# Scattering routed token rows: two tiles per half at the end of an attention stage, six batches instead of five, row bound in a register, row mix unrolled

**Profiler page.** How to read it: one execution, slowest core, us unless ns; L and a number is a source line. 1 busy time by engine, 2 the same in 40 slices (tenths; PEclk the granted TensorE clock), 3 DMA queues, 4 the chain that set the end, 5 groups by cost and what they waited for, 6 DMA issues and landing times. The chain is left out here.

```text
span 1031.0 us, 30258 instructions
## 1 busy us (share of the span) xinstructions
PE 905.7 (88%) x11572; PEld 696.8 (68%) x11593; DVE 839.5 (81%) x2240; ACT 677.4 (66%) x1740; POOL 576.2 (56%) x736
## 2 busy tenths in 40 slices
PE   8999999999999981399968999988888999967775
PEld 5888889988888871166636888864446877733332
DVE  5989988878899987056747999987997999969887
ACT  5888874357777750055436888877876787856653
POOL 6444401343437767522238888814564478768884
PEclk9999999999999995699989999998999999979998
DMA  8770000000000001355511111100000000000000
GB/s 225 159 290 2 3 2 1 2 2 2 3 5 31 28 32 50 99 162 158 158 48 33 35 31 33 26 3 1 2 2 2 3 1 3 3 1 16 22 21 26
DMA packets 60528, 44.44 MB, mean 43 GB/s; under 512 B 15196, under 2 KB 55781, under 8 KB 59366
## 3 DMA queue, kind: packets, MB, share of 16 engines
q1 hardware_dynamic: 55718, 34.09, 11.4%
q0 software_dynamic: 4096, 8.34, 2.8%
q10 hardware_dynamic: 576, 0.13, 0.1%
HBM read 23.73 MB, written 18.87 MB: 41 GB/s over the span
## 5 line engine op out<-in xcount | busy, mean ns | idle before, releaser
L2105 DVE TENSOR_REDUCE rowmax<-ps 128x16 f32<-128x1024 f32 x128 | 155.4, 1214 | 26.0 <-PE ps L729 25.1
L2111 DVE TENSOR_TENSOR sm<-ps,rowmax 128x512 f32<-128x512 f32 x256 | 164.9, 686 | 3.4
L1136 ACT ACTIVATE pr<-ps 128x512 f32<-128x512 f32 x256 | 139.0, 595 | 43.7 <-PE ps L798 38.4
L798 PE MATMUL ps<-cst,sm 128*128 128x128 f32 x1024 | 140.2, 278 | 11.1 <-DVE sm L2111 9.0
L756 PE MATMUL ps<-vbd,pr 128*64 128x18 f32 x4096 | 141.8, 212 | 1.3 <-issue 0.8
L756 PEld LDWEIGHTS ps<-vbd,pr 128*64 128x64 f32 x4096 | 134.1, 138 | 6.0 <-ACT pr L1136 1.6
L798 PEld LDWEIGHTS ps<-cst,sm 128*128 128x128 f32 x1024 | 112.9, 141 | 26.1 <-issue 18.5
L1523 POOL TENSOR_SCALAR xn<-x_sb,mv_all,rstd_all 128x128 f32<-128x128 f32 x122 | 97.8, 802 | 35.6 <-PE ps L693 28.4
L1016 ACT ACTIVATE qbd<-ps,bqp,cst 128x128 f32<-128x128 f32 x256 | 104.8, 464 | 5.7 <-PE ps L709 1.8
L1311 POOL DMA_INDIRECT big<-expert_out,row_g x64 | 68.9, 1077 | 38.4 <-DMA expert_out<-xn_all 22.8
L1327 POOL DMA_INDIRECT slots<-xn_all,row_s x64 | 65.1, 1017 | 32.8 <-DVE sm L2111 16.5
(11 more groups left out here) (322 smaller groups left out, 2345.7 us busy)
## 6 DMA issues: line engine op xcount, KB each, us to landing
slots<-hT SPq DMA_DIRECT2D x8, 1024.0 KB, 12.1
sm<-slots SPq DMA_DIRECT2D x32, 256.0 KB, 3.2
expert_out<-xn_all SPq DMA_DIRECT2D x16, 256.0 KB, 3.0
ew<-in_L_ffn_w SPq DMA_DIRECT2D x24, 128.0 KB, 2.6
out<-x_sb SPq DMA_DIRECT2D x32, 64.0 KB, 1.5
slots<-xn_all,row_s POOLq DMA_INDIRECT x64
big<-expert_out,row_g POOLq DMA_INDIRECT x64, 2.7
x_sb<-in_x SPq DMA_DIRECT2D x1, 512.0 KB, 4.5
```

Source lines behind the costliest of these rows:

```text
L798: last = nc.tensor.transpose(turned[b][:, r * P:(r + 1) * P], sm[x][:, c:c + P], ident)
L1136: nc.scalar.activation(pr[y][:, b, :], turned[b], ACT.Exp, scale=SCALE).then_inc(p_ready[y], 1)
L2105: v.tensor_reduce(row3, sc, AX.X, ALU.max).then_inc(rowmax_ready[x], 1)
L2111: v.tensor_tensor(sm[x][:, :].rearrange("p (r g k) -> p r g k", r=RG, k=S)[:, part], sc[:, part], row3[:, part].unsqueeze(3).broadcast_to( ...
```

**Timings so far.**

| what | value |
|---|---|
| three runs | 1029.19, 1030.95, 1032.35 us |
| profiled execution | 1032.81 us, span 1031.0 us |
| busy share: PE, DVE, ACT, POOL | 88%, 81%, 66%, 56% |
| scatters (L1327) | 64, mean 1017 ns, 305.3 to 424.7 us |
| gathers (L1311) | 64, mean 1077 ns |
| row mix (L2163) | 32, 400.0 to 412.1 us |
| PE, 400.0 to 425.7 us | 0.00 us busy |
| granted clock there | 0.50 |

**Task.**

```python
x = x + tanh(g_xattn[1]) * L1_xattn(ctx, layernorm(x), ctx, mask, ...)
x = x + tanh(g_ffn[1]) * L1_ffn(layernorm(x), router_w, router_b, w1, w2, w3)
x = x + tanh(g_xattn[2]) * L2_xattn(layernorm(x), ctx, ctx, ...)

def L1_ffn(x, ...):                       # 4096 tokens, E = 8, K = 2, cap = 1024
    scores = x_flat @ router_w + router_b
    top_scores, assign = top_k(scores, 2)
    gates = softmax(top_scores)
    onehot = one_hot(assign, 8)
    pos = cumsum(cumsum(onehot, 0), 1)    # the place of a token in its expert: a running count over all tokens
    mask = onehot * (pos < cap)
    grouped = rows of x put at (expert, pos)
    h = gelu((grouped @ w2) * (grouped @ w1))
    eo = h @ w3
    out = eo[expert, pos], or x itself where the expert had no room
    return sum over the two choices of out * gate
```

**Modification.** Halves 29 to 34 of the second attention scatter two tiles each (four transfers) instead of one, so that eight tiles are left for after the last half instead of fourteen. The last ten tiles are routed in batches of 4, 3 and 3 instead of 5 and 5. The bound of the row numbers is put in a register once instead of being given as a number with every scatter and gather. The scatters after the last half wait once per batch instead of twice per transfer. VectorE's loop that adds the dropped rows (the row mix) is written out.

```diff
--- before.py
+++ after.py
@@ -55,7 +55,7 @@
     return SIDE_STEPS * m + n
 
 
-BATCHES = ((0, 8), (8, 16), (16, 22), (22, 27), (27, 32))
+BATCHES = ((0, 8), (8, 16), (16, 22), (22, 26), (26, 29), (29, 32))
 ROUTE = 6
 GROUP, GROUPS = 4, T // 4
 
@@ -1297,6 +1297,8 @@
             nc.gpsimd.tensor_tensor(rstd_all[:, 0:FIRST], mv_all[:, :].rearrange("p (t c) -> p c t", c=2)[:, 1, 0:FIRST],
                                     neg_half.broadcast_to([P, FIRST]), ALU.pow).then_inc(pool_prep, 1)
 
+            last_slot = nc.gpsimd.to_reg(SLOTS - 1)
+
             def rstd(k, i, s):
                 t = i * NS + s
                 pool.wait_ge(mv_ready[s], IT * k + i + 1)
@@ -1310,7 +1312,7 @@
                 t = i * NS + s
                 nc.gpsimd.indirect_dma_start(
                     got[i % 2][s][:, k, :], None, eo_d, bass.IndirectOffsetOnAxis(ap=row_g[:, k, t:t + 1].bitcast(U32), axis=0),
-                    bounds_check=SLOTS - 1, oob_is_err=False).then_inc(got_in[i % 2][s], 16)
+                    bounds_check=last_slot, oob_is_err=False).then_inc(got_in[i % 2][s], 16)
 
             def rstd_early(u, n):
                 pool.wait_ge(early_eps[u % NS], n)
@@ -1319,22 +1321,25 @@
             def mixed_rstd(s, i):
                 rstd_early(i * NS + s, EARLY + i + 1)
 
-            def scatter(b, u, c):
+            def scatter(b, u, c, t=None):
                 if u == 0 and c == 0:
                     pool.wait_ge(settled, 16 * 15)
-                pool.wait_ge(rows_placed, b + 1)
-                pool.wait_ge(xn_kept[u % NS], u // NS + 1)
+                if t is not None:
+                    pool.wait_ge(rows_placed, b + 1)
+                    pool.wait_ge(xn_kept[u % NS], u // NS + 1)
                 nc.gpsimd.indirect_dma_start(
                     slots_d[c], bass.IndirectOffsetOnAxis(ap=row_s[:, c, u:u + 1].bitcast(U32), axis=0),
-                    xn_all[:, u * D:(u + 1) * D], None, bounds_check=SLOTS - 1, oob_is_err=False).then_inc(sent, 16)
+                    xn_all[:, u * D:(u + 1) * D], None, bounds_check=last_slot, oob_is_err=False).then_inc(sent, 16)
 
             def scattered(t):
 
 
-                u = t - (BATCHES[0][1] - 1 + ROUTE + 4)
-                if not 0 <= u < T or t >= T + 3:
-                    return None
-                return next(b for b, (first, end) in enumerate(BATCHES) if first <= u < end), u
+                first = BATCHES[0][1] - 1 + ROUTE + 4
+                pairs = T - 3
+                if not first <= t < T + 3:
+                    return []
+                tiles = [t - first] if t < pairs else [pairs - first + 2 * (t - pairs), pairs - first + 2 * (t - pairs) + 1]
+                return [(next(b for b, (begin, end) in enumerate(BATCHES) if begin <= u < end), u) for u in tiles]
 
             def over_blocks(dst, src, factor, width, op):
                 n = factor.shape[1]
@@ -1503,10 +1508,11 @@
                     rows, buf, freed = further, y, ahead
                     if l == 2 and t > T:
                         lower_blocks(t - T - 1, t - T - 1, None, None, None)
-                    if l == 1 and scattered(t) is not None:
+                    if l == 1 and scattered(t):
                         if prev is not None:
                             pool.wait_ge(sm_ready[y], subtracted(l, prev))
-                        scatter(*scattered(t), 0)
+                        for c in range(len(scattered(t))):
+                            scatter(*scattered(t)[0], c, t)
                     if rows is not None:
                         u = rows * NS + buf
                         xt = x_sb[:, u * D:(u + 1) * D]
@@ -1531,10 +1537,11 @@
                             gather(x, (t + 6) // NS, choice)
                         if t < -1:
                             mixed_rstd(x, (t + 4) // NS)
-                    if l == 1 and scattered(t) is not None:
+                    if l == 1 and scattered(t):
                         if new is not None:
                             pool.wait_ge(s_psum[x], IT * l + new + 1)
-                        scatter(*scattered(t), 1)
+                        for c in range(2 - len(scattered(t)), 2):
+                            scatter(*scattered(t)[-1], c, t)
                     if l == 0 and t == 0:
                         pool.wait_ge(dve_prep, FIRST_Y_BIAS)
                         for f in range(u):
@@ -1582,7 +1589,10 @@
             attention(1)
 
             for b, (first, end) in enumerate(BATCHES):
-                for u in range(max(first, scattered(T + 2)[1] + 1), end):
+                pool.wait_ge(rows_placed, b + 1)
+                for s in range(NS):
+                    pool.wait_ge(xn_kept[s], (end - 1 - s) // NS + 1)
+                for u in range(max(first, scattered(T + 2)[-1][1] + 1), end):
                     for c in range(2):
                         scatter(b, u, c)
             with pool.Fori(0, E) as e:
@@ -2156,11 +2166,9 @@
             dve.wait_ge(rows_ready, 1)
             for s in range(NS):
                 dve.wait_ge(xn_kept[s], IT)
-            with dve.Fori(0, IT) as i:
-                for s in range(NS):
-                    t = i * NS + s
-                    xt = x_sb[:, bass.ds(t * D, D)]
-                    v.scalar_tensor_tensor(xt, xn_all[:, bass.ds(t * D, D)], wx[:, bass.ds(t, 1)], xt, ALU.mult, ALU.add)
+            for t in range(T):
+                xt = x_sb[:, t * D:(t + 1) * D]
+                v.scalar_tensor_tensor(xt, xn_all[:, t * D:(t + 1) * D], wx[:, t:t + 1], xt, ALU.mult, ALU.add)
 
             w2, c2 = w_blk[:, 0:2, :].rearrange("p n d -> p (n d)"), q_s[:, 0, 0:2 * F2 // Q32]
             w3, w3_q = (a[:, 2:5, :].rearrange("p n d -> p (n d)") for a in (w_blk, w_q))
```

**Forecast.** GpSimd was taken to bound the kernel where the change acts. Moved scatters (2.2 us) and the register (2 and 0.3 us) were summed as 4.4 us off 1030.95, rounded to 1026.7 us, range 1022.8 to 1030.3.

**Outcome.** Change in run time: +0.2%.

The changed kernel takes 1033.72 us (median of 33 runs, 1030.65 to 1036.58); the kernel before, run beside it, 1031.42 us (33 runs, 1028.31 to 1037.45). The ratio is 1.002, 95% interval 1.0011 to 1.0029: about 2 us slower, where 4 us faster was forecast. The profiled execution took 1035.43 us, its span is 1033.6 us.

A forecast was written before the change was run, and what follows sets the result against it.

The forecast's parts named there:

- Waits and the unrolled mix are worth nothing: Scatters after the last half and VectorE's row mix: fewer waits and writing the mix out were counted as no gain.
- The prediction's way to a slower kernel: Late deviations delay routing; last two batches arrive 6 to 8 us late together, giving 1034 us; slower had chance 0.05.
- Two tiles per half: GpSimd's scatters from half 29 on: moving twelve forward fills idle time, 4.6 us won, 2.2 us left after give-back.
- The idle time of the halves: GpSimd without a gap from 366.76 on: scatters and deviations need 54.4 us, ending at 421.1 instead of 425.7.
- GpSimd's wait of 2.26 us in half 34: Half 34: tiles 22 and 23 need a batch that VectorE finishes only some 2.4 us later.
- The delay of the reciprocal deviations: Halves 29 on: 5.6 us of GpSimd work per 4.3 us half makes deviations later; half 33's ends near 395.
- The other wait: Scatters after the last half: no wait for row numbers counted; last batch ready near 412, needed near 416.
- The register: Gap of 0.30 us between scatters loses a move: 0.05 us per transfer, 2 us in 40 scatters, 0.3 in six gathers.
- The prediction's own terms, 2.2, 2 and 0.3 us: Moved scatters 2.2 us, register 2 us in 40 scatters and 0.3 in six gathers before third attention; summed as 4.4 us.

**Why the prediction was wrong.**

The main cause of the measured outcome, 2 us slower where 4 us faster was forecast, is the row mix written out, VectorE's pass that adds the dropped rows. Its 32 operations read both inputs from SBUF (the on-chip memory that holds the tiles; PSUM, in the table, is the second one) and run without a pause, one every 0.265 us for 8.49 us, and GpSimd, which at that time sends scatter after scatter, cannot finish one of them until the mix is over: that scatter took 7.04 us instead of 0.97, 6.07 us on the path that sets the end. With the mix alone put back into its loop the changed kernel took 1026.78 us, 0.9967 of the kernel before. Shown from four sides ("half 29 to last scatter" is the time from the first scatter of half 29 to the end of the last one):

| kernel | mix: us per operation | longest scatter from half 29, us | half 29 to last scatter, us | ratio to before |
|---|---|---|---|---|
| before | 0.37 (loop) | 1.10 | 58.93 | 1 |
| before, only the mix written out | 0.265 | 6.26 | 64.11 | 1.0062 |
| before, only the register | 0.37 (loop) | 1.11 | 59.03 | 0.9982 |
| changed | 0.265 | 7.04 | 62.72 | 1.002 |
| changed, mix back in its loop | 0.37 (loop) | 1.07 | 56.65 | 0.9967 |
| changed, mix written out with a pause after each operation | 0.42 | 1.04 | 56.67 | 0.996 |
| changed, mix written out, one input from PSUM | 0.261 | 1.04 | 56.61 | 0.9954 |

- **"Waits and the unrolled mix are worth nothing": the step that failed.** The prediction saw that the scatters did not wait for the mix and took its speed as free (VectorE idled 25.4 us after it in the kernel before). It never asked what a denser VectorE does to the engine beside it, which was on the critical path. The mix became 3.5 us shorter (12.0 to 8.5 us) where no one waited for it and cost 6 us where all waited. The waits were worth nothing, as forecast: the gap between two scatters after the halves is 0.30 us with a wait per batch as with two per transfer (a run with the waits alone was not made). The prediction's way to a slower kernel, the last two batches arriving 6 to 8 us late together, was not the cause: they cost 0.5 us.
- **Two tiles per half, forecast as 2.2 us: right, and for the reasons given.** With the mix back in its loop, half 29 to the last scatter took 56.65 us against 58.93: 2.28 us won. The idle time of the halves was filled: without two waits that came new, the 56.65 us would be 54.1, 4.8 us less than before (forecast 54.4 and 4.6). One of the two is GpSimd's wait of 2.26 us in half 34 for the row numbers of tiles 22 to 25 (forecast 2.4). The delay of the reciprocal deviations, which GpSimd makes between the scatters, came as worked out: that of half 33 ended 28.1 us after the start of half 29, the forecast had 28. (It put a half at 4.3 us; the first scatters of halves 29 to 32 before lie 4.93, 4.58 and 4.35 us apart, those after half 32 only 3.09. The end did not hang on that number.) Two tiles per half and six batches were always changed together, so the 2.3 us belong to both.
- **The other wait was thought not to come:** the scatter of tile 26 was held until the row numbers of the new fifth batch were there, 0.80 us idle instead of 0.30.
- **The register, forecast as 2.3 us, 0.05 us per transfer: the size came out by luck, the place and the reason were wrong.** It was to shorten the gap of 0.30 us between two scatters after the halves; that gap is 0.30 us with and without it, and the stream did not get shorter (59.03 against 58.93 us). No run shows a saving of 0.05 us per transfer. With the register alone the kernel is 1.9 us faster (0.9982, interval 0.9972 to 0.9992), of which 1.0 us shows between the first scatters of halves 17 and 29 (60.39 against 61.42 us), and 0.67 us less idle time stands before the first of these (3.02 against 3.69 us). How the shift comes about, instruction by instruction, was not settled.
- **The sum then closes:** register -1.9, two tiles -2.3, stalled scatter +6.1 us give +1.9; 0.2% of 1031.42 is +2.1. The prediction's own terms, 2.2, 2 and 0.3 us, give 4.5 and not 4.4, which changes nothing. Without the stall a forecast of that size would have held: the changed kernel with the loop was 3.4 us faster, interval 2.2 to 4.6 (1 - 0.9979 and 1 - 0.9955 of 1030.59). But that agreement rests in part on the register, whose size was luck.

What GpSimd and VectorE share. The Trainium skill, page "SBUF — State Buffer", section "Who interferes with whom", says that VectorE and GpSimd share one pair of SBUF ports, which one of them holds for a whole instruction, and that "A DVE instruction with two SBUF inputs contends with a GpSimd instruction that reads SBUF". The runs agree: a mix as dense stalled a scatter for 6 us with two inputs from SBUF and not at all with one of them in PSUM. That a port is what GpSimd waits for is the Trainium skill's account; no run here shows which access of a scatter is held up. The Trainium skill speaks there of one instruction; that a scatter stayed unfinished over more than twenty VectorE instructions in a row is what these runs add, and pauses of about 0.1 us are enough to undo it: some 0.08 us after each operation where VectorE was drained, some 0.13 us after every second one in the loop.

**What to carry to other kernels.**

Before making an idle engine's loop denser, look at who runs beside it: if VectorE operations read two inputs from SBUF back to back while GpSimd issues indirect transfers that the next stage waits for, the loop's own small pauses are worth keeping, or a drain after each operation is worth adding (the changed kernel with it took 0.996 of the time before, with the work unchanged). One input in PSUM also kept the scatters short (0.9954), but that kernel left the dropped rows out; what it would cost to bring the real rows to PSUM was not measured. An engine whose time is free can still take time from one whose time is not. A change of several parts is best measured part by part: here one part, thought harmless, lost 6 us and the rest together won 3.4.

**What the runs showed that was not expected.**

- Of the scatters that ran beside the dense mix, the first ones kept their 0.97 to 1.00 us (two in the changed kernel, three where only the mix was written out, the first of each begun before the mix), and the next one took the whole rest of the mix: it started 2.30 us after the start of the mix in the changed kernel and 3.07 us after it where only the mix was written out. Both ended some 0.85 us after the mix (420.14 against 419.29, 406.83 against 405.99). Why the first ones get through was not tried.
- A bound given in a register instead of as a number did not change the gap or the length of a lone scatter, but made twelve halves of the second attention 1.0 us shorter, to within 0.06 us alike in all five kernels that had it (60.37 to 60.43 us from the first scatter of half 17 to that of half 29, against 61.41 and 61.42 us in the two without).
